# A two-layer transformer block on eight cores: first norm's order, sign pre-pass blocks, second norm's turn and mix

**Trace summary.** One profiled execution on the slowest core, in us unless ns is written; L12 is line 12 of the kernel. 1 busy time (PEld: TensorE's weight loads), 2 busy tenths in 40 slices (PEclk: granted clock), 3 DMA queues, 4 the chain that ended last, 5 costly groups with the idle time before them and its releaser, 6 DMA issues.

```text
span 6017.3 us, 74303 instructions; the slowest of 8 cores (5937.2 to 6017.3 us)
## 1 busy us (share of the span) xinstructions
PE 5215.6 (87%) x28675; PEld 2395.8 (40%) x28675; DVE 1865.3 (31%) x3021; ACT 1637.7 (27%) x2485; POOL 253.7 (4%) x364
## 2 busy tenths in 40 slices
PE   4777999999899979999999999995059899998887
PEld 2334333444333434444444444442024444443333
DVE  2312122220000123333333333335643226566100
ACT  1221345541100144444444443111001113224100
POOL 0001000000000000000000000000000000000000
PEclk8788999999999989999999999997579998887898
DMA  5216212236544588897888876429635664565322
GB/s 114 64 54 73 25 25 28 36 42 71 83 84 91 110 205 206 193 214 177 217 192 191 214 181 144 76 45 134 107 45 70 97 143 138 179 191 205 128 91 84
DMA packets 393159, 717.32 MB, mean 119 GB/s; under 512 B 123209, under 2 KB 273865, under 8 KB 347570
## 3 DMA queue, kind: packets, MB, share of 16 engines
q0 software_dynamic: 234256, 320.92, 33.4%
q1 hardware_dynamic: 141154, 383.26, 21.1%
q10 hardware_dynamic: 17408, 8.39, 0.5%
HBM read 805.68 MB, written 151.40 MB: 159 GB/s over the span
## 4 chain that ended last, share of the span: by engine, by line
PE 71%; DMA 14%; DVE 5%; ACT 4%; issue 3%; SPq 1%; DVEq 0%; ACTq 0%; another core or an unknown queue 0%; POOL 0%; POOLq 0%
PE pb L871 14%; PE pb L886 9%; PE pb L1306 8%; PE pb L1500 6%; PE pb L677 5%; PE pb L378 4%; PE pb L530 4%; PE pb L753 4%; DMA wrf<-f1w 3%; PE pb L1163 3%; DMA wrf<-f2w 3%; PE pb L1173 3%; PE pb L468 2%; DMA wr<-Wo 2%; PE pb L761 2%
## 5 line engine op out<-in xcount | busy, mean ns | idle before, releaser
L871 PE MATMUL pb<-x_lat,wr 128*128 128x512 bf16 (+1 forms) x6144 | 973.2, 321 | 100.3 <-ACT hx L909 96.7
L886 PE MATMUL pb<-hx,wr 128*128 128x512 bf16 (+1 forms) x6144 | 948.9, 317 | 0.0
L871 PEld LDWEIGHTS pb<-x_lat,wr 128*128 128x128 bf16 x6144 | 464.9, 99 | 603.7 <-issue 133.2
L886 PEld LDWEIGHTS pb<-hx,wr 128*128 128x128 bf16 x6144 | 459.1, 98 | 484.7
L909 ACT ACTIVATE hx<-pb 128x512 bf16<-128x512 f32 (+1 forms) x768 | 304.5, 474 | 1176.9 <-PE pb L871 1176.9
L1500 PE MATMUL pb<-wr,xq 128*128 128x512 bf16 x2048 | 480.9, 399 | 66.4 <-DVE rsb L1544 51.4
L1306 PE MATMUL pb<-xq1f,wr 128*128 128x512 bf16 x2048 | 499.2, 413 | 0.0
L944 DVE TENSOR_TENSOR y_acc<-y_acc,pb 128x512 f32<-128x512 f32 x720 | 339.9, 527 | 501.9 <-PE pb L886 501.9
L922 DVE TENSOR_TENSOR hx<-hx 128x1088 bf16<-128x1088 bf16 x256 | 185.4, 724 | 696.8 <-ACT hx L909 696.8
L847 ACT ACTIVATE sgb<-wrf 128x2048 bf16<-128x2048 f32 x128 | 245.1, 1915 | 461.2 <-DMA wrf<-f1w 238.5
L624 ACT ACTIVATE pT<-pb,c_bias 128x512 bf16<-128x512 f32 x448 | 284.0, 646 | 285.7 <-PE pb L551 121.8
(11 more groups left out here) (229 smaller groups left out, 4640.4 us busy)
## 6 DMA issues: line engine op xcount, KB each, us to landing
wr<-w1g POOLq DMA_DIRECT2D x64, 1024.0 KB, 11.2
wrf<-f1w SPq DMA_DIRECT2D x64, 1024.0 KB, 13.2
wr<-w2g POOLq DMA_DIRECT2D x64, 1024.0 KB, 12.6
s_sgn<-sgb SPq DMA_DIRECT2D x128, 512.0 KB, 10.7
wrf<-f2w SPq DMA_DIRECT2D x64, 1024.0 KB, 12.3
wr<-s_sgn POOLq DMA_DIRECT2D x64, 1024.0 KB, 5.7
s_h<-hs SPq DMA_DIRECT2D x46, 512.0 KB, 5.0
hb<-s_h SPq DMA_DIRECT2D x46, 512.0 KB, 5.4
```

Source lines behind the costliest of these rows:

```text
L871: m = t.matmul(k.pb[m_grp(u) + si][0:128, 0:wd], w[:, lc * 512 + (j % 4) * 128:lc * 512 + (j % 4) * 128 + 128], k.x_lat[:, lc * EXT + s0:l ...
L886: m = t.matmul(k.pb[m_grp(u) + si][0:128, 0:wd], w[:, ic * 512 + (j % 4) * 128:ic * 512 + (j % 4) * 128 + 128], k.hx[e % 2][:, ic * EXT + ...
```

**Old kernel.**

| | us |
|---|---|
| median of 3 runs | 6010.07 |
| lowest, highest | 5976.48, 6518.42 |
| the profiled execution, its own time | 6018.73 |
| its span (slowest core, core 1) | 6017.3 |
| spans of all cores | 5937.2 to 6017.3 |

**Task.**

```python
x = L0_attn_x                                   # (4, 2048, 2048)
xn = layernorm(x)
x = x + attn(xn) + moe(xn)                      # layer 0; moe: 32 experts, latent width 1024, and a shared expert
xn = layernorm(x)                               # second norm
x = x + time_mix(xn) + bit_ffn(xn)              # layer 1

def attn(x):       # 16 heads, causal, linear position bias
    q, k, v = x @ Wq + bq, x @ Wk + bk, x @ Wv + bv
    ...
def moe(x):
    x_lat = x @ fc1.T
    h = relu2(einsum('tl,eil->eti', x_lat, w1)) * cw.T[:, :, None]
    y_lat = einsum('eti,eli->tl', h, w2)
    return relu2(x @ shared_up.T) @ shared_down.T + y_lat @ fc2.T
def time_mix(x):
    xx = concat([x[:, 1:2], x[:, :-1]], axis=1) - x
    k, r = (x + xx * time_mix_k) @ Wk.T, (x + xx * time_mix_r) @ Wr.T
    state = scan(state * w + relu(k))           # over the rows of a sequence
    return layernorm((state * r) @ Wv.T) * ln_gamma + ln_beta
def bit_linear(x, w, b):                        # used twice, inner width 8192
    x_q = quantise_to_8_bits(rms_norm(x))
    return x_q @ (sign(w) * mean(abs(w))).T + b
```

**Change tried.** First norm: the cast of tile i+1 (`ln_hi`) goes ahead of V's evictions on ScalarE; V's 64 units are listed in `VU` (the first 16 by column block, for four row tiles) and dealt out by `VAT`, so many after each tile; the constants are loaded after the first three row tiles, and the gate weights come from the host in the layout of their tile. Pre-pass: blocks of 128x1024, eight for each of the 32 experts, five load buffers and four store buffers instead of two of each. Shared expert's second half (`os_pool`): its first four weight loads no longer wait for the stage before. Second norm: TensorE turns both the normalised and the quantised rows into `xn1` and `xq1f`, the stores of both to HBM and the DMA transposes go, and the next row tile is loaded ahead of the store of the scales. Mix: works from `xn1`, four operations for each feature block; the first pair of the projections follows it block by block. Barriers 3, 4 and 5 go; the products of the scan go in place.

```diff
+VU = [(vt, ob) for ob in range(4) for vt in range(4)] + [(vt, ob) for vt in range(4, 16) for ob in range(4)]
+VAT = [0, 1, 2, 3, 16, 20, 24, 28, 32, 36, 40, 44, 48, 52, 56, 60, 62, 64]
 def ln_sp(k, s):
...
+    ln_load(k, s, 0)
+    s.dma_start(out=k.c_idb[:], in_=k.identb.ap()).then_inc(k.ci_ld, 16)
+    ln_load(k, s, 1)
+    for i in range(2, NLN):
+        if i == 3:
...
+            s.dma_start(out=k.gwf[:], in_=k.gate_w).then_inc(k.c_ld, 16)
+        s.wait_ge(k.tr_hi, i - 1)
+        s.wait_ge(k.tr_lo, min(i - 1, 9))
+        ln_load(k, s, i)
 def ln_act(k, a):
+    ln_hi(k, a, 0)
     for i in range(NLN):
...
         for half in range(2):
             a.wait_ge(k.tr_hi, i + 1)
             a.activation(dst[:, 8 * half:8 * half + 8, :], ...
-        if i >= 1 and i - 1 != HALO:
-            v_evict(k, a, v_tile(i - 1))
-    v_evict(k, a, 15)
+        if i + 1 < NLN:
+            ln_hi(k, a, i + 1)
+        for n in range(VAT[i - 1] if i else 0, VAT[i]):
+            v_evict(k, a, n)
+    for n in range(VAT[16], 64):
+        v_evict(k, a, n)
 def ln_pe(k, t):
-    t.wait_ge(k.c_ld, 16 * NCL)
+    t.wait_ge(k.ci_ld, 16)
...
+        for n in range(VAT[i - 1] if i else 0, VAT[i]):
+            v_proj(k, t, n)
 def os_pool(k, g):
-    g.wait_ge(k.su_mm, 40)
     for ob in range(4):
         for q in range(4):
             ring_load(k, g, G_OS + 6 * ob + q, ...
+        if ob == 0:
+            g.wait_ge(k.su_mm, 40)
-NPP = 128
+NPP, NWB, NSG = 8 * E, 5, 4
 def pp_act(k, a, n):
+    a.wait_ge(k.pp_ld[n % NWB], 16 * (n // NWB + 1))
+    if n >= NSG:
+        a.wait_ge(k.pp_st[n % NSG], 16 * (n // NSG))
+    a.activation(k.sgb[n % NSG][:], k.wrf[n % NWB][:], AF.Sign).then_inc(k.pp_a, 1)
...
+    a.activation(k.ppj[:], k.wrf[n % NWB][:], AF.Abs, accum_out=k.wabs[:, n:n + 1]).then_inc(k.pp_a, 1)
 def m_act(k, a):
...
-        for n in pp_blocks(e):
+        for n in range(8 * e, 8 * e + 8):
             pp_act(k, a, n)
+def n_trans(k, t, ti, kind):
+    r = QTS[ti][1]
+    src = (k.xnb, k.xqb)[kind][ti % 2]
+    t.wait_ge(k.n_a, 4 * ti + 3 + kind)
+    for half in range(2):
...
+        for c8 in range(8):
+            c = 8 * half + c8
+            m = t.transpose(k.pbb[6 + half][:, c8 * 128:c8 * 128 + r], src[0:r, c * 128:(c + 1) * 128], k.c_idb[0:r, 0:r])
+        m.then_inc(k.n_tr, 1)
 def n_sp(k, s):
...
         s.dma_start(out=k.s_x1[t0:t0 + r, :], in_=k.x1t[ti % 2][0:r, :]).then_inc(k.x1n_st, 16)
-        s.wait_ge(k.n_a, 4 * ti + 3)
-        s.dma_start(out=k.s_xn1[t0:t0 + r, :], in_=k.xnb[ti % 2][0:r, :]).then_inc(k.xn1_st[ti % 2], 16)
...
-        s.dma_start(out=k.s_xq1[t0 + lo - LB:t0 + r - LB, :], in_=k.xqb[ti % 2][lo:r, :]).then_inc(k.xq1_st[ti % 2], 16)
+def mix_dve(k, v):
...
+    for cc in range(NCC):
+        x, d, n = k.xn1[:, cc * EXT:(cc + 1) * EXT], k.md[cc % 2], mixed(cc - 1)
...
+        v.tensor_sub(d[:, 1:EXT], x[:, 0:EXT - 1], x[:, 1:EXT]).then_inc(k.mx_v, 1)
...
+        v.tensor_copy(d[:, LB:LB + 1], k.dfix[:, cc:cc + 1]).then_inc(k.mx_v, 1)
...
+        v.scalar_tensor_tensor(k.xk[:, cc * EXT:(cc + 1) * EXT], d[:], k.c_mk[:, cc:cc + 1], x, ALU.mult, ALU.add).then_inc(k.mx_v, 1)
+        v.scalar_tensor_tensor(k.xr[:, cc * OWN:(cc + 1) * OWN], d[:, LB:EXT], k.c_mr[:, cc:cc + 1], x[:, LB:EXT], ALU.mult, ALU.add).then_inc(k.mx_v, 1)
 def kr_pe(k, t):
     for hp in range(11):
         wk = ring_wait(k, t, G_KR + 2 * hp)
+        if hp == 0:
+            wr = ring_wait(k, t, G_KR + 1)
+            for cc in range(NCC):
+                t.wait_ge(k.mx_v, mixed(cc))
+                kr_k(k, t, wk, 0, cc)
+                kr_k(k, t, wk, 1, cc)
+                kr_r(k, t, wr, 0, cc)
...
 def ov_sp(k, s):
-    for cc in range(NCC):
-        s.dma_start_transpose(out=k.xq1f[:, cc * OWN:(cc + 1) * OWN], ...
```

More of the change, by code:

```diff
@@ L123, in percore_prep @@
     return dict(x_all=x_all, attn_bias=np.ascontiguousarray(bias.astype(f32).transpose(2, 0, 1).reshape(128, NH * 36)),
-                tri=tri, hmask=hmask, scan_gate=gate, qoff=np.ascontiguousarray(qoff), sel_prev=sel_prev)
+                tri=tri, hmask=hmask, scan_gate=gate.astype(BF), qoff=np.ascontiguousarray(qoff), sel_prev=sel_prev)
 EXT_SEGS = [(0, 512), (512, 512), (1024, 64)]
@@ L166, in ring_table @@
 def ring_table(k):
-    used = [(k.v_mm, 60 + n // 2 + 1) for n in range(8)]
+    used = [(k.v_mm, 61 + n // 2) for n in range(8)]
     used += [(k.q_mm, h + 1) for h in range(NH)]
@@ L187, in ring_table @@
             at = (0, 1, 2, 3, 8, 9, 10, 11)[i]
+        if i in (G_Q, G_OS):
+            at = 0
         loads[at] += 1
@@ L237, in ln_fm, with ln_load @@
     return t[:].rearrange("p (c t) -> p c t", t=width)[:, :, c0:c0 + r]
-def ln_sp(k, s):
[L241 to L247, removed]
+VU = [(vt, ob) for ob in range(4) for vt in range(4)] + [(vt, ob) for vt in range(4, 16) for ob in range(4)]
+VAT = [0, 1, 2, 3, 16, 20, 24, 28, 32, 36, 40, 44, 48, 52, 56, 60, 62, 64]
+def ln_load(k, s, i):
+    r0, r, _, own = LNT[i]
+    s.dma_start(out=k.xt[i % 2][0:r, :], in_=k.x_all[r0:r0 + r, :]).then_inc(k.ln_ld[i % 2], 16)
+def ln_sp(k, s):
+    ln_load(k, s, 0)
[3 more added lines that the diff above has]
+        if i == 3:
             s.dma_start(out=k.c_idf[:], in_=k.ident.ap()).then_inc(k.c_ld, 16)
-            s.dma_start(out=k.c_idb[:], in_=k.identb.ap()).then_inc(k.c_ld, 16)
             s.dma_start(out=k.c_bias[:], in_=k.attn_bias).then_inc(k.c_ld, 16)
@@ L269, in ln_pool, with ln_hi @@
             ring_load(k, g, G_V + 2 * ob + half, k.Wv.rearrange("(cc p) o -> p cc o", p=128)[:, half * 8:half * 8 + 8, ob * 512:(ob + 1) * 512])
+def ln_hi(k, a, i):
+    r, b = LNT[i][1], ln_base(i)
+    st2 = k.st2 if i % 2 == 0 else k.st3
+    a.wait_ge(k.ln_v, b + 6)
+    a.activation(st2[0:r], st2[0:r], AF.Sqrt).then_inc(k.ln_a, 1)
+    a.wait_ge(k.ln_v, b + 8)
+    if i >= 2:
+        a.wait_ge(k.tr_hi, i - 1)
+    a.activation(k.xb[i % 2][0:r, :], k.xt[i % 2][0:r, :], AF.Copy).then_inc(k.ln_a, 1)
 def ln_act(k, a):
+    ln_hi(k, a, 0)
     for i in range(NLN):
[L274 to L283, removed]
+        r, dst = LNT[i][1], ln_fm(k, i)
         for half in range(2):
@@ L287, in ln_act, with v_evict @@
                          AF.Copy).then_inc(k.hi_ev, 1)
-        if i >= 1 and i - 1 != HALO:
-            v_evict(k, a, v_tile(i - 1))
-    v_evict(k, a, 15)
[L293 to L303, removed]
+        if i + 1 < NLN:
[4 more added lines that the diff above has]
+        v_evict(k, a, n)
+def v_evict(k, a, n):
+    vt, ob = VU[n]
+    a.wait_ge(k.v_mm, n + 1)
+    if n >= 4:
+        a.wait_ge(k.v_st[n % 4], 16 * (n // 4))
+    a.activation(k.vst[n % 4][:], k.pb[4 + n % 4][0:128, 0:512], AF.Copy).then_inc(k.v_ev, 1)
+    a.wait_ge(k.v_ev, n + 1)
+    a.dma_start(out=k.s_v[2 * ob:2 * ob + 2, vt].rearrange("q p c -> p q c"),
+                in_=k.vst[n % 4][:].rearrange("p (q c) -> p q c", q=2)).then_inc(k.v_st[n % 4], 16)
 def ln_dve(k, v):
@@ L367, in v_proj @@
-def v_proj(k, t, i):
-    x, vt = ln_fm(k, i), v_tile(i)
-    t.wait_ge(k.hi_ev, 2 * i + 2)
[L371 to L380, removed]
+    t.wait_ge(k.ci_ld, 16)
@@ new lines, in ln_pe @@
+    for i in range(NLN):
+        _, r, _, own = LNT[i]
+        t.wait_ge(k.ln_a, 2 * i + 2)
+        if i:
+            t.wait_ge(k.hi_ev, 2 * i)
+        for c in range(NCC):
+            m = t.transpose(k.pbb[c // 8][:, (c % 8) * 128:(c % 8) * 128 + r], k.xb[i % 2][0:r, c * 128:(c + 1) * 128], k.c_idb[0:r, 0:r])
+        m.then_inc(k.tr_hi, 1)
+        if own:
+            t.wait_ge(k.ln_v, ln_base(i) + 9)
+            if i:
+                t.wait_ge(k.lo_ev, 2 * i)
+            for c in range(NCC):
+                m = t.transpose(k.pbb[2 + c // 8][:, (c % 8) * 128:(c % 8) * 128 + r], k.xl[i % 2][0:r, c * 128:(c + 1) * 128], k.c_idb[0:r, 0:r])
+            m.then_inc(k.tr_lo, 1)
+        for n in range(VAT[i - 1] if i else 0, VAT[i]):
+            v_proj(k, t, n)
@@ new lines, in ln_pe, with v_proj @@
+    for n in range(VAT[16], 64):
+        v_proj(k, t, n)
+    t.wait_ge(k.c_ld, 16 * NCL)
+def v_proj(k, t, n):
+    vt, ob = VU[n]
+    i = vt if vt < HALO else vt + 1
+    x = ln_fm(k, i)
+    t.wait_ge(k.hi_ev, 2 * i + 2)
+    if n >= 4:
+        t.wait_ge(k.v_ev, n - 3)
+    for half in range(2):
+        w = ring_wait(k, t, G_V + 2 * ob + half)
+        for c8 in range(8):
+            cc = 8 * half + c8
+            m = t.matmul(k.pb[4 + n % 4][0:128, 0:512], x[:, cc, :], w[:, c8 * 512:(c8 + 1) * 512],
+                         start=(cc == 0), stop=(cc == NCC - 1))
+    m.then_inc(k.v_mm, 1)
@@ L930, in m_dve2 @@
         v.wait_ge(k.pp_a, 2 * NPP)
-        v.wait_ge(k.pp_st[0], 8 * NPP)
-        v.wait_ge(k.pp_st[1], 8 * NPP)
+        for i in range(NSG):
+            v.wait_ge(k.pp_st[i], 16 * NPP // NSG)
     for j in range(8):
@@ L969, in n_pool @@
         ring_load(k, g, G_F2 + ob, k.fc2.rearrange("(lc p) o -> p lc o", p=128)[:, :, ob * 512:(ob + 1) * 512])
-def n_pe(k, t):
```

(147 more changed lines are left out.)

138 lines of the change are left out of this document (43 added, 95 removed).

**Effect.** Faster: a run takes 6.8% less time than it did.

| | before | after |
|---|---|---|
| the profiled execution, its own time, us | 6018.73 | 5591.61 |
| its span (slowest core), us | 6017.3 | 5590.1 |
| spans of all cores, us | 5937.2 to 6017.3 | 5539.0 to 5590.1 |
| lowest of all runs, us | 5976.48 | 5591.61 |

The ratio of after to before is 0.9325, with a 95% interval of 0.9259 to 0.9392: faster, by some 400 us.

A forecast was written before the change was run, and what follows sets the result against it. TensorE, busy 87% of the span, was taken as the bound, its idle time as the possible gain. Terms 35 + 75 + 11 + 70 + 25 + 125 = 341 us, taken as 350 off 6010: 5660 us, range 5570 to 5780.

The forecast's parts named there:

- Second norm, the tiles' pace: Second norm's tail: a row tile takes 15 us instead of about 20 without the two row stores, about 25 us gained.
- Mix and barriers: Mix before the projections: three wide operations a block, 65 us instead of 150, 23 us of matmuls underneath: 125 us gained.
- First norm: Start of kernel: 35 us from TensorE's wait for gate weights, 75 us from its waits for cast rows.
- Experts: Expert stage: five half-size buffers prefetch during evictions, removing 70 us of TensorE's waits; the first expert still waits.
- Shared expert: Shared expert: the longest of TensorE's waits for its weights goes, 11 us.
- The way to no gain: Pre-pass: smaller transfers saturate the DMA engines, each expert takes 68 us instead of 59, about 6020 us; no separate chance.

**Why the prediction was right.**

It gave 5660 us with a range of 5570 to 5780 us; the profiled execution took 5591.6 us and the ratio is 0.9325 (0.9259 to 0.9392). The main cause is that waits which each ended last in their own stage are gone: by the median core the stretch from the experts to the first pair of projections fell from 379 to 225 us, the start to Q's first matmul from 497 to 371 us, and the experts from 2013 to 1930 us. These are 362 of the 389 us of all stages, and they add up: with the first norm's part alone the kernel took 0.9786 of its time before, with the second norm's part alone 0.9716, which together make 5721 of 6017 us; less the 84 us by which a spread of the pre-pass over all experts alone shortened their stage, and the 22 us of the changed order of the weight ring alone, that is 5615 us, where 0.9325 gives 5611 us. The two ratios are known to 0.4% and 1.1%, 26 and 64 us, so agreement within 4 us is chance; what the runs show is that the parts add up within some tens of us. By whole times alone they do so too: the spread and the changed ring order took 0.984 and 0.993 of the time before, in one execution each, and the four ratios multiply to 0.929.

**Second norm, the tiles' pace** (said: 25 us, from 20 to 15 us a tile without the two row stores; over nine tiles these two figures would be 45 us). From the first addition to the norm's last operation it took 131 us instead of 163 us, 32 us, by the mechanism that was named. By all cores' medians a row tile's store landed after 10.8 us instead of 16.8 us, from issuing it to the landing of the tile reloaded in its place it took 19.1 us instead of 28.6 us, and a tile took 14.2 us instead of 18.4 us. VectorE's additions, which wait for the reloaded rows, before (core 1, 4080 to 4425 us) and after (core 3, 3860 to 4110 us; busy us, mean ns, idle before):

```profile
L1039 DVE TENSOR_TENSOR x1t<-x1t,pb 128x512 f32<-128x512 f32 (+1 forms) x36 | 22.4, 681 | 56.0 <-DMA x1t<-s_x 43.7 <-PE pb L979 11.9 <-DVE xnf L1079 0.5
```

```profile
L1093 DVE TENSOR_TENSOR x1t<-x1t,pb 128x512 f32<-128x512 f32 (+1 forms) x36 | 22.4, 682 | 28.3 <-DMA x1t<-s_x 27.1 <-DVE xnf L1133 0.7 <-PE pb L1015 0.4
```

These waits for reloads were 34 to 44 us on the cores before; after, 27 and 34 us on cores 3 and 2, where the store still took a median of 17 to 19 us and the norm 152 to 157 us, and 5 to 12 us on the other six. The shortest tile in either kernel is 14.1 us, VectorE's own work on one, so on those six cores VectorE, and hardly the memory any more, paces the norm. Loading the next tile ahead of the scales' store gave nothing: in both kernels the reload was issued 0.1 us after the store had landed (median).

**Mix and barriers** (said: 125 us; three wide operations a block, some 65 us in all, 23 us of matmuls under it, no transposed read). Measured: the mix 66.6 us instead of 145.7 us; from its end to the end of the first pair 11.9 us instead of 33.0 us; from the norm's last operation to the mix 3.6 us instead of 18.5 us. Together 115 us. With the first pair held back until the whole mix was done, the 11.9 us became 34.7 us and the mix stayed 66.6 us, so 79 us are arithmetic and 23 us overlap. What the old mix spent was VectorE's nineteen operations a block, not the transposed reads: on core 1 VectorE waited 18.7 us for those in all, nearly all of it ahead of the first block. The first operation of a block, before (4080 to 4425 us):

```profile
L1121 DVE TENSOR_SCALAR st<-c_mk 128x1 f32<-128x1 f32 x16 | 2.5, 154 | 21.2 <-DMA xn1c<-s_xn 18.7 <-DVE xr L1141 2.4
```

**First norm** (said: 35 us of the wait for the gate weights, 75 us of those for the cast). Both terms of the right kind and 16 us short of the 126 us measured. The first wait of TensorE fell from 53.2 to 17.0 us, 36 us. The waits for cast rows and low parts fell from 105.8 us to 28.7 us, and a new one of 21.7 us came, for ScalarE's eviction of the turned rows, which V's units of the last eight tiles now directly follow: 55 us net. The 6.0 us of waits for Wv's loads went, too. What the sum left out is the clock. V's matmuls and the turning of the cast rows, before (core 1, 0 to 500 us) and after (core 3, 0 to 375 us; busy us, mean ns of one):

```profile
L378 PE MATMUL pb<-wr,xe_fm 128*128 128x512 bf16 x256 | 68.8, 436 | 0.0
L378 PE MATMUL pb<-wr,xp_fm 128*128 128x512 bf16 x256 | 66.1, 423 | 0.0
L378 PE MATMUL pb<-wv,xe_fm 128*128 128x512 bf16 x256 | 59.7, 392 | 6.0 <-DMA wv<-Wv 6.0
L378 PE MATMUL pb<-wv,xp_fm 128*128 128x512 bf16 x256 | 56.6, 379 | 0.0
L354 PE MATMUL pb<-c_idb,xb 128*128 128x128 bf16 (+1 forms) x272 | 30.8, 305 | 145.2 <-ACT xb L282 92.0 <-DMA gwf<-gate_w 53.2
```

```profile
L399 PE MATMUL pb<-wr,xe_fm 128*128 128x512 bf16 x256 | 62.4, 406 | 0.0
L399 PE MATMUL pb<-wr,xp_fm 128*128 128x512 bf16 x256 | 61.6, 403 | 21.7 <-ACT xp_fm L302 21.7
L399 PE MATMUL pb<-wv,xp_fm 128*128 128x512 bf16 x256 | 56.6, 379 | 0.0
L399 PE MATMUL pb<-wv,xe_fm 128*128 128x512 bf16 x256 | 56.1, 379 | 0.0
L371 PE MATMUL pb<-c_idb,xb 128*128 128x128 bf16 (+1 forms) x272 | 20.0, 233 | 37.1 <-ACT xb L293 37.1
```

The same 1024 matmuls took 251.2 us before and 236.7 us after, and all 416 turning matmuls 46.6 and 31.9 us. By the traces' records TensorE had the lower level of the clock (1.2 of 2.4 GHz) for 164 us of this stretch before and for 72 us after (medians). With these two, 14.5 and 14.7 us, the parts come to 127 us.

**Experts** (said: 70 us, by five half-size buffers that prefetch; the first expert still waits). The time was right within 13 us, and the first expert's wait stayed, 42.0 us before and 40.5 us after: its blocks have no second phase to lie under. The mechanism was mis-assigned, so the size is in part luck. Putting four blocks of the old size in each of the 32 experts, with the two buffers of before, gave 1928 us, all of the gain. With the change's buffers and blocks but as many columns in an expert as before, the stage took 1963 us. So the spread over 32 experts, which the prediction named only in passing, is enough by itself; buffers without it bring 50 of 82 us. Late loads as such cost nothing: with the spread alone ScalarE waited longer for them than before, 587 instead of 461 us, and after the change it waits for store buffers, 332 us. ScalarE's sign operations in the expert stage, before, with the spread alone, and after (each on the slowest core; busy us, mean ns, idle before):

```profile
L847 ACT ACTIVATE sgb<-wrf 128x2048 bf16<-128x2048 f32 x128 | 245.1, 1915 | 461.2 <-DMA wrf<-f1w 238.5 <-DMA wrf<-f2w 222.3 <-issue 0.2
```

```profile
L847 ACT ACTIVATE sgb<-wrf 128x2048 bf16<-128x2048 f32 x128 | 245.2, 1916 | 587.2 <-DMA wrf<-f1w 313.4 <-DMA wrf<-f2w 273.7
```

```profile
L865 ACT ACTIVATE sgb<-wrf 128x1024 bf16<-128x1024 f32 x256 | 270.7, 1058 | 332.4 <-DMA s_sgn<-sgb 332.1
```

What decides is how long ScalarE's run of blocks in an expert lasts, waits included. Behind the first expert its median was 36 us before, 28 us with the spread alone, 34 us with the buffers alone and 22 us after. In none of these four kernels did a run below 34 us make TensorE wait; beyond that each further microsecond cost about one (runs of 37 to 38 us 3.3 us on average). That is more than the 29.5 us of TensorE's second phase, because TensorE does two more units of 3.7 us, of the next first phase, before it needs an output bank that ScalarE has emptied.

Halving the blocks made ScalarE's sign operation 1058 ns instead of 1915 ns, so two halves cost 201 ns more. The Trainium skill, "VectorE: DVE Perf Modes", section on the TRN2 errata, gives ScalarE a fixed 224 cycles at 1.2 GHz besides one a column; an estimate worked out from it is 1040 and 1893 ns, with which this trace agrees to 2%.

Here too the clock gave some more: the first phase's matmuls took 953.6 us on the slowest core after, 973.2 us before, and the waits fell by 56 us.

**Shared expert** (said: 11 us, the longest wait). Its two halves are 15 us shorter, and on the slowest cores the waits for its weights fell from 35.4 to 19.9 us. The change also restarts the weight ring at its first slot for the second half, which put fc2's loads on slots that come free earlier; the prediction did not price that. With it alone TensorE no longer waited for fc2's weights, yet the second norm was not shorter (381 against 379 us), since the stores paced it; together with the new norm it is worth up to 21 us, the difference between 246 us without it and 225 us with it.

**The way to no gain** (smaller transfers saturate the DMA engines, 68 us an expert) did not come: DMA engines were busy 0.79 in the expert stage against 0.83, and the period is 59.0 us.

Of the 68 us between 5660 us and the time measured, 39 us are the stages' sum of 389 us against the 350 us of the prediction. The rest is within the difference between the slowest cores and the median: on cores 0 and 1 the profile of before had 57 us more in a product that the change doesn't touch, at a granted clock of 0.83.

**What to carry to other kernels.**

Read a wait's price with the matmuls behind it: in the experts 56 us of waits that went returned 20 us of matmul time besides, as TensorE had the lower clock for less of the stage (87 us before, 44 us after, medians). Where a side job rides on an engine in a loop, spread it over all rounds before buffering it deeper; what counts is whether its share of a round, its waits included, ends before the next round needs the engine (here 34 us, although the phase that leaves it alone is 29.5 us). And as fc2's loads show, an edit that shifts which slot a load takes can remove a wait that was free before and starts to cost once the stage beside it is faster, so price a part in the kernel in which it will stand.

**What had not been expected.**

The store of a 1 MB row tile is uneven across the cores: after the change its median was 9 to 12 us on six cores and 17 to 19 us on the two that took longest over the norm, while a core's first store landed in 3.9 to 10.6 us; what sets the two cores apart no run shows. With the spread of the pre-pass alone the median over all cores was 21.1 us instead of 16.8 us, and the norm with its mix took 20 us longer than before. Its cores began it within 33 us of each other instead of 98 us, so that they may have met at the memory, but this was not tried; after the change, with two of the three row stores gone, they began within 39 us too.

The difference `md` of the mix took 1284 ns for 1087 columns, 1.8 times the 726 ns of a product of three bf16 tiles of 1088 columns in the experts; `md` is f32. The Trainium skill, "VectorE: DVE Perf Modes", section on what auto-detection checks, says that a two-source operation gets its faster mode only if every tensor is 16-bit; the two durations agree with that. One operand of `md` also begins one column, two bytes, after the other, and no run here made `md` bf16, so the two are not told apart.
